# A graph layer on eight cores: one strip turned on the chip instead of loaded, eight units multiplied without a split, three steps moved

**Profiler page.** How to read it: one execution, slowest core, us unless ns; L and a number is a source line. 1 busy time by engine, 2 the same in 40 slices (tenths; PEclk the granted TensorE clock), 3 DMA queues, 4 the chain that set the end, 5 groups by cost and what they waited for, 6 DMA issues and landing times.

```text
span 433.0 us, 7409 instructions; the slowest of 8 cores (430.1 to 433.0 us)
## 1 busy us (share of the span) xinstructions
PE 415.5 (96%) x1906; PEld 323.5 (75%) x1906; DVE 357.0 (82%) x507; ACT 349.3 (81%) x438; POOL 0.9 (0%) x9
## 2 busy tenths in 40 slices
PE   1999999999999999999999899999999999999997
PEld 1545566878888888887887687678878888787896
DVE  1536656898899998999998899999898989989921
ACT  2565847789999997999987899998797988979721
POOL 0000000000000000000000000000000000000000
PEclk9999999999999999999999999999999999999999
DMA  7999999999999999999999999999999999999000
GB/s 213 311 333 342 317 338 333 340 324 321 333 339 330 316 338 325 302 341 330 335 325 339 341 313 297 327 341 343 319 307 345 352 337 299 342 340 334 4 2 25
DMA packets 36760, 130.92 MB, mean 302 GB/s; under 512 B 4336, under 2 KB 4848, under 8 KB 36720
## 3 DMA queue, kind: packets, MB, share of 16 engines
q1 hardware_dynamic: 36720, 130.45, 91.5%
HBM read 130.17 MB, written 0.26 MB: 301 GB/s over the span
## 4 chain that ended last, share of the span: by engine, by line
PE 74%; DMA 13%; DVE 5%; ACT 4%; issue 3%; DVEq 0%; ACTq 0%; SPq 0%
PE ps L924 20%; PE ps L918 18%; PE ps L919 18%; DMA raw<-adj_nat 9%; PE ps L911 7%; PE ps L894 7%; DMA raw<-adj_t 3%; PE ps L939 2%; ACT hi L698 2%; DMA x<-x_in 1%; PE ps L851 1%; DVE more_lo L828 1%; DVE s_lo L828 1%; ACT own L625 1%; DVE lo_slot L828 1%
## 5 line engine op out<-in xcount | busy, mean ns | idle before, releaser
L698 ACT ACTIVATE hi<-raw 128x1024 fp32r<-128x1024 f32 x194 | 200.2, 1053 | 37.5 <-DMA raw<-adj_nat 19.7
L918 PE MATMUL ps<-hi,s_hi 128*128 128x512 f32 x240 | 97.8, 407 | 0.0
L919 PE MATMUL ps<-hi,s_lo 128*128 128x512 f32 x240 | 93.6, 390 | 0.0
L918 PE MATMUL ps<-hi,node_hi 128*128 128x512 f32 x214 | 88.5, 414 | 0.0
L828 DVE TENSOR_TENSOR lo_slot<-raw,hi 128x1024 fp32r<-128x1024 f32 x66 | 80.5, 1220 | 6.7 <-ACT hi L698 5.4
L919 PE MATMUL ps<-hi,node_lo 128*128 128x512 f32 x214 | 83.5, 390 | 0.0
L828 DVE TENSOR_TENSOR more_lo<-raw,hi 128x1024 fp32r<-128x1024 f32 x59 | 71.1, 1218 | 13.4 <-PE ps L924 10.1
L919 PEld LDWEIGHTS ps<-hi,s_lo 128*128 128x128 f32 x240 | 45.1, 188 | 10.5 <-issue 1.7
L918 PEld LDWEIGHTS ps<-hi,s_hi 128*128 128x128 f32 x240 | 45.1, 188 | 10.5 <-issue 1.7
L918 PEld LDWEIGHTS ps<-hi,node_hi 128*128 128x128 f32 x214 | 40.2, 188 | 11.5 <-issue 3.8
L919 PEld LDWEIGHTS ps<-hi,node_lo 128*128 128x128 f32 x214 | 40.2, 188 | 10.1 <-issue 2.4
(11 more groups left out here) (75 smaller groups left out, 465.9 us busy)
## 6 DMA issues: line engine op xcount, KB each, us to landing
raw<-adj_nat SPq DMA_DIRECT2D x128, 512.0 KB, 11.6
raw<-adj_t SPq DMA_DIRECT2D x94, 512.0 KB, 10.3
more_raw<-adj_t SPq DMA_DIRECT2D x18, 512.0 KB, 10.4
own<-own_t SPq DMA_DIRECT2D x4, 512.0 KB, 11.5
x<-x_in SPq DMA_DIRECT2D x3, 512.0 KB, 12.4
x<-x_in SPq DMA_DIRECT2D x2, 256.0 KB, 6.0
out<-x SPq DMA_DIRECT2D x2, 128.0 KB, 1.7
w_sb<-w_in SPq DMA_DIRECT2D x1, 64.0 KB, 7.3
```

The lines of the kernel that those rows point to most:

```text
L698: nc.scalar.activation(hi_of(u), source(u), ACT.Copy).then_inc(hi_done, 1)
L918: nc.tensor.matmul(ps[:, bank, :], still_hi[:, tile, :], moving, start=first, stop=False)
L919: nc.tensor.matmul(ps[:, bank, :], still_lo[:, tile, :], moving, start=False, stop=False)
```

**Timings so far.**

| what | value |
|---|---|
| median of 3 runs | 435.36 us (434.41 to 435.41) |
| span of the profiled execution, slowest core | 433.0 us (cores 430.1 to 433.0) |
| TensorE busy | 415.5 us, 96% |
| VectorE busy | 357.0 us, 82% |
| ScalarE busy | 349.3 us, 81% |
| DMA | 130.92 MB, mean 302 GB/s |
| loads of 512 KB from adj_nat, adj_t, own_t | 128, 112, 4 |

**Reference program.**

```python
# x: (4096, 128), adj: (4096, 4096), both float32
h = relu(layernorm(x))
x_spec = einsum('nk,nc->kc', adj, h)
x = x + einsum('nk,kc->nc', adj, exp(-evals * max(t, 1e-8))[:, None] * x_spec)
h = relu(layernorm(x))
msg = h @ W + B
sens = exp(-(1.0 / adj - 1.0) ** 2 / (2.0 * 0.25))
weights = where(adj < 1.0, sens, 0.0)
out = x + weights @ msg
```

**Patch.** Four things are changed together.

1. In the last spectral segment the tiles 4 to 7 (the rows of the second chunk) come last. Their four units of the last strip are turned by 8 transposes each on TensorE, at units 138, 139, 143 and 144, and copied by ScalarE into `far`. So groups 12 to 15 of the second chunk (units 156 to 159) need no load from `adj_t`.
2. Units 152 to 159 are whole. Their stationary operand is read from the scaled sums in `work`, which therefore stay there until unit 159 is done; lane 0 of the weights is held as long.
3. The first chunk's steps run 2 to 3 units later (copy and add at 163, stats at 164, the layer norm's logarithm at 168, centre at 173).
4. `far` lies in the memory of `h2`, so the ones of `h2` and the first chunk's centre wait for unit 159.

```diff
+FAR_CHUNK = 1
+FAR_TILES = range(BLOCK * FAR_CHUNK, BLOCK * (FAR_CHUNK + 1))
+FAR_GROUPS = range(GROUPS - GROUPS // STRIPS, GROUPS)
 def stream():
...
     if f > 0:
         order = order[BLOCK:]
+        if f == len(SEGMENTS) - 1:
+            order = [i for i in order if i not in FAR_TILES] + list(FAR_TILES)
         for i in range(BLOCK):
             order.insert(OWN_FROM + OWN_SPACE * i, i)
     return order
...
 KEPT_BY_DVE = (1,)
+FAR = [AT[SPECTRUM, len(SEGMENTS) - 1, i, STRIPS - 1] for i in FAR_TILES]
+FAR_TURN = (H_END - 1, H_END, H_END + 4, H_END + 5)
+FAR_COPY = (H_END + 5, H_END + 5, H_END + 10, H_END + 11)
+FAR_BANKS = (4, 2, 4, 2)
 KEEP_BANKS = ((2, 0, 6), (2,), (2,), (2,))
 END = len(UNITS)
...
 WHOLE_TILES = ((*range(10), *range(10, 32, 2)), (), (), ())
 WHOLE_GROUPS = (6,)
+STAGED_CHUNKS, STAGED_GROUPS = (0, 1), tuple(range(GROUPS - GROUPS // STRIPS, GROUPS))
+def is_staged(u):
+    return UNITS[u][0] == DIFFUSE and UNITS[u][1] in STAGED_CHUNKS and UNITS[u][2] in STAGED_GROUPS
     kind = UNITS[u][0]
     return kind == MESSAGE or kind == SPECTRUM and UNITS[u][2] in WHOLE_TILES[UNITS[u][1]] or \
-        kind == DIFFUSE and UNITS[u][2] in WHOLE_GROUPS
+        kind == DIFFUSE and UNITS[u][2] in WHOLE_GROUPS or is_staged(u)
 WHOLE_K = [PIECES * g + i for g in WHOLE_GROUPS for i in range(PIECES)]
...
 NTH_SPLIT = {u: n for n, u in enumerate(SPLIT)}
-LOADED = [u for u, unit in enumerate(UNITS) if unit[0] != MESSAGE and not is_own(u)]
+def is_far(u):
+    return UNITS[u][0] == DIFFUSE and UNITS[u][1] == FAR_CHUNK and UNITS[u][2] in FAR_GROUPS
+LOADED = [u for u, unit in enumerate(UNITS) if unit[0] != MESSAGE and not is_own(u) and not is_far(u)]
 NTH_LOADED = {u: n for n, u in enumerate(LOADED)}
 MORE_RAW = 2
...
         uses[slot] += 1
         nth_use.append(uses[slot])
-        free_at[slot], user[slot] = u, u
+        free_at[slot], user[slot] = FAR_TURN[FAR.index(u)] if u in FAR else u, u
     return slots, before, nth_use
...
     if m == LAST:
         return {step: u + 2 for step in ("copy", "add", *LN_LAGS, "centre")} | {"turn": u + 1}
-    if m in (0, LAST - 1):
+    if m == 0:
+        return {"copy": u + 8, "turn": u + 2, "add": u + 8, "stats": u + 9, "aggr": u + 9, "ln": u + 13, "exp": u + 13,
+                "nr1": u + 13, "nr2": u + 13, "rstd": u + 14, "shift": u + 14, "centre": u + 18}
+    if m == LAST - 1:
         return {"copy": u + 5, "turn": u + 2, "add": u + 6, "stats": u + 7, "aggr": u + 7, "ln": u + 11, "exp": u + 11,
                 "nr1": u + 11, "nr2": u + 11, "rstd": u + 12, "shift": u + 12, "centre": u + 16}
     steps = {"copy": u + 5, "turn": u + 3, "add": u + 8, "centre": u + 24}
...
 WEIGHT_LAGS = {"mag": 0, "ln": 4, "inv": 5, "z": 7, "sq": 11, "exp": 12, "mask": 14}
 LANES = 2
+STAGED_END = max(u for u in range(END) if is_staged(u))
 WEIGHT_SPACE = 12
-    ended = [[("spec", f, SEG_END[f] + 4, SEG_END[f] + 14) for f in range(len(SEGMENTS))], []]
+    ended = [[("spec", f, SEG_END[f] + 4, SEG_END[f] + 14) for f in range(len(SEGMENTS) - 1)], []]
+    ended[0].append(("spec", len(SEGMENTS) - 1, H_END + 4, STAGED_END + 1))
     found, start = [], 0
     for g in range(GROUPS):
         u = max(OWN_AT[g] + 4, start + WEIGHT_SPACE)
...
     h2_memory = sb("h2_memory", [P, -(-TILES * (C + 1) // 256) * 256])
     h2 = h2_memory[:, :TILES * (C + 1)].rearrange("p (t c) -> p t c", c=C + 1)
+    far = h2_memory[:, :len(FAR_GROUPS) * UNIT].rearrange("p (g n) -> p g n", n=UNIT)
     s_hi = sb("s_hi", [P, TILES - len(WHOLE_K), C], F32R)
     s_lo = sb("s_lo", [P, TILES - len(WHOLE_K), C], F32R)
...
     own_here = sem("own_here")
     own_turned = sem("own_turned")
+    far_turned = sem("far_turned")
+    far_kept = sem("far_kept")
     dve_kept = sem("dve_kept")
     act_kept = sem("act_kept")
     hi_done = sem("hi_done")
...
         if UNITS[u][0] == MESSAGE:
             return own[:, PARTS * UNITS[u][1] + UNITS[u][2], :]
+        if is_far(u):
+            return far[:, UNITS[u][2] - FAR_GROUPS[0], :]
         return own[:, UNITS[u][2], :] if is_own(u) else raw_of(u)
     def wait_own(eng, g):
...
             ps[:, keep_bank(n):keep_bank(n) + PIECES, :].rearrange("p b (t n) -> p (b t) n", n=P)
+    def far_place(n):
+        return far.rearrange("p g (t n) -> p (g t) n", t=PIECES)[:, :, n * P:(n + 1) * P], \
+            ps[:, FAR_BANKS[n]:FAR_BANKS[n] + PIECES, :].rearrange("p b (t n) -> p (b t) n", n=P)
     def wait_source(eng, u):
         if UNITS[u][0] == MESSAGE:
...
             wait_own(eng, UNITS[u][2])
+        elif is_far(u):
+            eng.wait_ge(far_kept, len(FAR))
         else:
             eng.wait_ge(raw_here[RAW_SLOT[NTH_LOADED[u]]], 16 * RAW_USE[NTH_LOADED[u]])
...
                 if kind == MESSAGE:
                     continue
-                if is_own(u):
+                if is_own(u) or is_far(u):
                     continue
                 n = NTH_LOADED[u]
                 before = RAW_BEFORE[n]
...
                         sp.wait_ge(own_turned, KEPT.index(before) + 1)
+                    if before in FAR:
+                        sp.wait_ge(far_turned, FAR.index(before) + 1)
                 if kind == SPECTRUM:
                     src = adj_nat[UNITS[u][3], UNITS[u][2]]
                 else:
...
                                     pattern=[[-1, P]], channel_multiplier=1).then_inc(const_ready, 1)
-            pool.wait_ge(unit_used, H_END + 1)
+            pool.wait_ge(unit_used, AT[DIFFUSE, FAR_CHUNK, GROUPS - 1] + 1)
             nc.gpsimd.memset(h2[:, :, C:C + 1], 1.0).then_inc(ones_ready, 1)
         @block.scalar
...
                     act.wait_ge(centred, c + 1)
                     nc.scalar.activation(block_of(node_hi, c), block_of(h, c), ACT.Copy).then_inc(h_hi_ready, 1)
+                for n in range(len(FAR)):
+                    if FAR_COPY[n] == u:
+                        act.wait_ge(far_turned, n + 1)
+                        act.wait_ge(unit_used, H_END + 1)
+                        nc.scalar.activation(*far_place(n), ACT.Copy).then_inc(far_kept, 1)
                 for n in here(KEEP_AT, "act", u):
                     act.wait_ge(own_turned, n + 1)
...
                     rstd_start(CHUNKS + m)
                 for m in here(TAIL_AT, "centre", u):
+                    if m == 0:
+                        act.wait_ge(unit_used, AT[DIFFUSE, FAR_CHUNK, GROUPS - 1] + 1)
                     centre(CHUNKS + m, block_of(h2, m)[:, :, :C], block_of(x, m), ACT.Relu)
                 for j in here(WEIGHT_AT, "ln", u):
...
                         if kind == "spec":
                             dve.wait_ge(s_ready, sum(SEGMENTS[n]))
+                            if n == len(SEGMENTS) - 1:
+                                dve.wait_ge(unit_used, STAGED_END + 1)
                         else:
                             dve.wait_ge(weight_done, n + 1)
                     nc.vector.tensor_scalar(lane_of(j).bitcast(I32), own[:, j, :].bitcast(I32), SIGN_OFF, None,
...
                         if kind == SPECTRUM:
                             still = h[:, b, :]
+                        elif is_staged(u):
+                            k = PIECES * b + i
+                            still = scaled(len(SEGMENTS) - 1, k // BLOCK)[:, k % BLOCK, :]
                         else:
                             still = s_whole[:, PIECES * WHOLE_GROUPS.index(b) + i, :]
                         last = nc.tensor.matmul(ps[:, bank, :], still, source(u)[:, i * BANK:(i + 1) * BANK],
...
             pe.wait_ge(const_ready, 4)
             for u in range(END):
+                for n in range(len(FAR)):
+                    if FAR_TURN[n] == u:
+                        wait_source(pe, FAR[n])
+                        if n < 2:
+                            pe.wait_ge(s_scaled, sum(SEGMENTS[-2]))
+                            wait_kept(pe, len(KEPT) - 1)
+                        else:
+                            pe.wait_ge(far_kept, n - 1)
+                        for j in range(UNIT // P):
+                            last = nc.tensor.transpose(
+                                ps[:, FAR_BANKS[n] + j // BLOCK, j % BLOCK * P:(j % BLOCK + 1) * P],
+                                raw_of(FAR[n])[:, j * P:(j + 1) * P], ident[:, :])
+                        last.then_inc(far_turned, 1)
                 for n in here(KEEP_AT, "turn", u):
                     v = KEPT[n]
```

**Estimate beforehand.** The prediction took TensorE to set the end, almost level with the loads: 6.4 us added less 4.8 us idle time given back, plus some 0.3 us idle left, makes 435.4 + 1.9 = 437.3 us, between 434.8 and 439.6.

**Outcome.** The kernel now needs 1.4% more time.

The changed kernel takes 440.38 us (median of 5 runs, 439.79 to 442.47) against 434.67 us (5 runs, 434.32 to 435.41) for the kernel before: 1.0136 times as long, 95% interval 1.0116 to 1.0157 (a ratio with its interval is an estimate over the runs, and can lie up to 0.001 from the quotient of the two medians). That is 5.7 us slower. The profiled execution has a span of 438.8 us on its slowest core, core 7, against 433.0 us.

The account below looks back on a forecast made before the run.

Parts of the forecast that it names:

- That TensorE sets the end: Where the change acts, TensorE and loads run almost level; TensorE's chain has no gaps from 290 us to the end.
- The added work: On TensorE, units 152 to 159 whole add 2.9 us and four turned tiles 3.5 us, together 6.4 us.
- The idle time given back: TensorE's 4.8 us idle from 200 to 289.79 us; fewer loads and splits remove most, some 0.3 us left.
- That the first chunk's later steps, and the lane of `work` that is held until unit 159, have slack and cost nothing: The first chunk's later steps and the lane held to unit 160 have slack and cost nothing by themselves.
- The strongest other side: Timed executions hold more waiting for loads and splits than the trace; relief outweighs added matmuls: 433.5 us; chance of faster 0.14.

**Why the prediction was wrong.**

The forecast was 437.3 us, +1.9 us: 6.4 us added on TensorE, 4.8 us of its idle time mostly given back. The kernel took 440.38 us against 434.67 us, +5.7 us, outside the range that ended at 439.6 us.

**The main cause of the measured outcome: TensorE was given 6.4 us more work on the line that sets the end, and almost nothing of its idle time was given back for it.** Between units 137 and 258 of the stream (median of the cores) TensorE needs 179.8 us before and 185.6 us after, 5.8 us more. Of this 6.4 us are added multiplications and transposes; its stalls fall by only 0.62 us, from 5.29 to 4.67 us.

**That TensorE sets the end: right.** From the transposes of the third chunk on (289.79 us before, 295.53 us after) the two traces of core 7 run 5.74 us apart to the end (0.58 us of them from ahead of the change), with DMA, VectorE and ScalarE all having less to do.

**The added work: right.** Eight units took 13.74 us as whole units, 1.72 us each against 1.36 us split, 2.8 us more in all. Four tiles of eight transposes added 3.56 us. A whole unit's two fp32 multiplications of 512 columns take 0.86 us each, a single fp32r matmul of that size 0.227 us: 3.8 times. The page "FP8 and Floating Point Precision" of the Trainium skill (section "TensorE Precision Notes") says that true FP32 takes four passes through the array; the trace agrees, and with three fp32r matmuls in a split against four passes, leaving the split out costs TensorE time.

**The idle time given back (4.5 of 4.8 us): wrong, the step that failed.** It put the idle time down to late loads and to full engines, and took for granted that four loads and eight splits less would remove it. The amount was about right: by the median of the cores, stalls at units 138 to 179 are 4.9 us. But on the first chip only 0.6 us of them went. There were three kinds:

- Stalls at units 146 to 160, 1.2 us (median of the cores; up to 2.5 us at units 149 and 150 on one core), were mostly late loads. But those loads are issued ahead of the four that the change leaves out. With the four loads left out and nothing added, the kernel took 439.6 us against 440.1 us, by the estimate over the runs a ratio of 0.9998 (0.9985 to 1.0010), and these stalls remained, with 3.3 us on that chip, the second. What removed them was the turning itself: with 32 transposes put in at the same places, thrown away, and every load kept, they fell to 0.1 us. TensorE came later, so the loads had caught up. So this gain can't exceed the added work that buys it.
- Stalls of about 0.73 and 0.58 us at units 140 and 142 (0.82 us for the first in one trace), in every trace. With small ones beside them they make 1.65 us before and 1.68 us after. The slots for VectorE's part of the split move to other memory there; VectorE waits 1.4 us for the end of unit 139 before it can fill the first. Neither loads nor less splitting later touches that. No run took it away, so this cause is read from the trace alone.
- Stalls of 2.0 us at units 161 to 179, where VectorE has the layer norm's steps between the splits. Most of these could have been given back, as the next paragraph shows, and were not; they grew to 2.5 us.

**That the first chunk's later steps, and the lane of `work` that is held until unit 159, have slack and cost nothing: wrong.** The lane's next user waits on VectorE for unit 159, and VectorE stands still there for 11.5 us, more than the 9.8 us of splits that the whole units took off it. The change puts the first chunk's addition and statistics behind that wait, so they meet the splits of the third chunk. With these steps alone moved back to their old units, the changed kernel took 441.3 us instead of 443.4 us (ratios to the kernel before 1.0050 and 1.0093, in intervals that don't overlap), and the stalls at units 161 to 179 fell from 2.5 to 0.3 us. That is 2.1 us; taken from the 5.7 us of the first chip it leaves an estimated 3.6 us. The other 1.7 us to the forecast's 1.9 us are the size of the stalls of the second kind, 1.7 us, which nothing in the change touches. The lane was still held, so it is the steps behind the wait that cost, and not the hold alone. The page "DVE: scalar operands, raw-bit mode, write accounting and state across instructions" of the Trainium skill (section "Flops that outlive an instruction") calls VectorE's queue one in-order queue, and the trace agrees: addition, statistics and splits, none of which needs the lane, start only after the 11.5 us.

**How the parts share the time.** On a second chip, where the kernel before takes 440.1 us, turning alone (units split, steps at their old places) costs 0.20% (0.00 to 0.40%), the whole units with all loads kept and the later steps 0.75% (0.57 to 0.93%). On a third, where it takes 439.4 us, the whole change costs 0.93% (0.76 to 1.10%). The turning is nearly free on the second because TensorE would otherwise wait some 3 us at units 146 to 160 (3.3 us without the four loads, 2.7 us with whole units and every load); on the first chip, where it waits 1.2 us, the whole change costs 1.36%. The turning alone was not run on the first. Whether the late steps cost anything without the held lane, or in a kernel whose units are all split, was not run.

**The strongest other side**, a gain from relief larger than the added work, did not come about: of the relief by four loads less nothing showed, and that of VectorE and ScalarE, 8.9 and 5.2 us, passed as idle time. With the steps at their old places VectorE's relief is worth something, 0.3 us of stalls at units 161 to 179 against 2.0 us in the kernel before, but these 1.7 us are less than the 2.8 us that the whole units cost.

**What to carry to other kernels.**

Before counting an idle time as recoverable, name the instruction that ends each piece of it, and check that the change acts ahead of that instruction in its queue: work that is taken away later in the stream can't help, and a delay put in front of a load stall hides at most as much as it costs. When a buffer is held longer, look at what stands behind its next user in that engine's order; whatever does not need the buffer belongs in front of the wait, since the engine is idle there anyway. Trading a split for an fp32 multiplication is worth it only where the waiting for the splitting engine that it removes is larger than what it adds on TensorE, here 0.36 us a unit.

**What the runs showed of the hardware.**

The same kernel, with nearly the same granted clock (0.992 to 1.000 by core), took 434.7 us on one chip, 440.1 us on a second and 439.4 us on a third. The second has more waiting for loads: 3.3 us at units 146 to 160 in the run without the four loads, which is as fast as the kernel before, and 2.7 us with whole units and every load, against 1.2 us in the trace of the kernel before on the first. That is not all: unit 137 begins its lo matmuls at 224.3 us (median of the cores) in the trace of the kernel before on the first chip, and at 226.5 and 227.7 us on the second in the runs with four loads left out and with 32 transposes thrown away, which are the same program up to there. Why the second chip is later stays open. The cost of the change differs with the chip: 1.36% on the first, 0.93% on the third.
